# Two batches at a time by seven block products instead of eight, with x A^T as column-tiled float32 matmuls

## Chip, cores and metric

One NeuronCore of one Trainium2 chip. The metric is device time in microseconds of one execution, the median of the runs; lower is better.

## The reference

For each of 128 batches, with x of shape (128 batches, C = 128 channels, T = 1024), float32:

```python
w = weights[conditions]                          # (128, C, D): one 128x128 matrix per batch
x = x + einsum('bct,bcd->bdt', x, w)
H = einsum('btd,od->bto', x, W)                  # W: 1024x1024; here the "t" of x is the channel axis
xa = einsum('btd,brd->btr', x, A[adapter_idx])   # rank 16, 8 adapters
delta = einsum('btr,bor->bto', xa, Bm[adapter_idx]) * scalings[adapter_idx]
x = x + H + delta
```

The first line multiplies along the channels, the second along T, so their order can be exchanged: with Z = x (I + W^T) + s (x A^T) B^T, the output is (I + w)^T Z.

## The kernel before, in words

The engines' programs are written out by hand, each engine's list in its own block, and ordered by semaphores. A float32 value is split into a high part (rounded to float32r by a cast on ScalarE) and a low part (the difference, on VectorE, GpSimd for the 128x128 matrices); a product is then three matmuls: high x high, high x low, low x high.

The weights I + W^T stand split in `w_parts`, 8 blocks of 128 contraction rows, each row 1024 columns wide with 16 columns of A^T of the adapter on the left (for even batches) or on the right (for odd ones): 1040 columns, cut into pieces of 348, 348 and 344, one bank of PSUM each (`PIECES`, `z_ps`). A is so a part of the main stream. `main_product` (L225) runs for each k of 8 blocks 3 parts x 3 pieces = 72 matmuls a batch, the moving side being the weights, the stationary side a 128x128 block of x.

One batch behind runs the rest of a batch, put into the stream of the next one's main product: after block 0 `turn_xa` (L233) transposes the two parts of x A^T, after block 2 `low_rank_product` (L243) adds xa B^T from `b_stack` (all 8 adapters' B, selected by a register), and after block 5 `final_product` (L253 to L255) multiplies with (I + w), two halves of 512 columns, three matmuls each. In between ScalarE casts x (L305), wc (L309), xa (L313), Z (L319) and copies half of the output (L325); VectorE makes x_lo (L371), xa (L382, L386), z_lo (L395) and copies the other half (L403); GpSimd places A (L445, L446) and adds the identity and splits wc (L452, L455). SP issues all DMA: per batch one x of 512 KB, one wc of 64 KB, one store of 512 KB. At the start SP loads W in 8 pieces (L170), writes B's parts to a scratch in device memory (L186) and reads them back four times into `b_stack` (L191).

Of the kernel before, what the change touches and what calls it, by code (L numbers as in the profile page):

```python
# [5 lines left out]
F32 = mybir.dt.float32  # L6
# [5 lines left out]
SLOTS = 2  # L12


def bass_cond_then_lora(nc: bass.Bass, x_t, cond, adapter, cond_w, w_t, a_t, b_t, scalings, out):
# [9 lines left out]

# [3 lines left out]
    NA = scalings.shape[1]  # L33
    R = b_t.shape[0] // NA
    HALF = O // 2
    assert C == P and D == P and T == K * P and O == T and R == 16 and NA * R == P and B % 2 == 0


    ROW = R + O + R
    A_COLS = (0, R + O)  # L40

    PIECES = (((0, 348), (348, 348), (696, 344)), ((R, 348), (R + 348, 348), (R + 696, 344)))
    NP = len(PIECES[0])

    STEP = 32
    GROUPS = P // STEP
    B_TURN = 3

    LOW_RANK_AT, FINAL_AT = 2, 5
    LOW_RANK_AT_FIRST, FINAL_AT_FIRST = 5, 7  # L50

    def z_piece(slot, j):

        first, width = PIECES[slot][j]
        lo, hi = max(first, R), min(first + width, R + O)
        return lo - first, lo - R, hi - lo


    XA_BANK = (0, NP - 1)
    XA_AT = tuple(A_COLS[s] - PIECES[s][XA_BANK[s]][0] for s in range(SLOTS))  # L60

    with ExitStack() as ctx:
# [8 lines left out]


        x_raw = [sb(f"x_raw{s}", [P, K * C], F32) for s in range(SLOTS)]
        x_hi = [sb(f"x_hi{s}", [P, K * C], F32R) for s in range(SLOTS)]
        x_lo = [sb(f"x_lo{s}", [P, K * C], F32R) for s in range(SLOTS)]
        wc_raw = [sb(f"wc_raw{s}", [P, D], F32) for s in range(SLOTS)]
        wc_hi = [sb(f"wc_hi{s}", [P, D], F32R) for s in range(SLOTS)]
        wc_lo = [sb(f"wc_lo{s}", [P, D], F32R) for s in range(SLOTS)]
        scal_b = [sb(f"scal_b{s}", [P, 1], F32) for s in range(SLOTS)]
        out_sb = [sb(f"out_sb{s}", [P, O], F32) for s in range(SLOTS)]  # L80
        z_hi = sb("z_hi", [P, O], F32R)
        z_lo = sb("z_lo", [P, O], F32R)
        xa_parts = sb("xa_parts", [P, P], F32R)
        xa_t = sb("xa_t", [P, P], F32R)

        w_parts = sb("w_parts", [P, 2 * K, ROW], F32R)
        a_parts = sb("a_parts", [P, 2 * K, P], F32R)
        a_raw = sb("a_raw", [P, K, P], F32)
        w_raw = sb("w_raw", [P, K, O], F32)
        b_raw = sb("b_raw", [P, O], F32)  # L90
        b_parts = sb("b_parts", [P, 2, O], F32R)


        b_stack = sb("b_stack", [P, NA, O], F32R)
        b_scratch = nc.dram_tensor("b_scratch", (2, NA, R, O), F32).ap()
        scal = sb("scal", [P, NA], F32)
        ident = sb("ident", [P, P], F32)
        ident_r = sb("ident_r", [P, P], F32R)
        cond_sb = sb("cond_sb", [1, B], I32)
        adapter_sb = sb("adapter_sb", [1, B], I32)  # L100

        z_ps = [[psum(f"z_ps{s}_{j}") for j in range(NP)] for s in range(SLOTS)]
        out_ps = [psum(f"out_ps{h}") for h in range(2)]


        idx_loaded = sem("idx_loaded")
        x_loaded = [sem(f"x_loaded{s}") for s in range(SLOTS)]
        wc_loaded = [sem(f"wc_loaded{s}") for s in range(SLOTS)]
        stored = [sem(f"stored{s}") for s in range(SLOTS)]
        w_loaded = [sem(f"w_loaded{k}") for k in range(K)]  # L110
        a_loaded = sem("a_loaded")
        b_loaded = sem("b_loaded")
        scal_loaded = sem("scal_loaded")
        b_parts_saved = sem("b_parts_saved")
        b_stacked = sem("b_stacked")
# [3 lines left out]
        ident_r_ready = sem("ident_r_ready")  # L119
        b_cleared = sem("b_cleared")  # L120
        xa_cleared = sem("xa_cleared")
        w_eye_added = sem("w_eye_added")
        w_hi_ready = sem("w_hi_ready")
        w_lo_ready = sem("w_lo_ready")
        a_hi_ready = sem("a_hi_ready")
        a_lo_ready = sem("a_lo_ready")
        b_hi_ready = sem("b_hi_ready")
        b_lo_ready = sem("b_lo_ready")

        x_hi_ready = sem("x_hi_ready")  # L130
        x_lo_ready = sem("x_lo_ready")
        wc_eye_added = sem("wc_eye_added")
        wc_hi_ready = sem("wc_hi_ready")
        wc_lo_ready = sem("wc_lo_ready")
        a_slot_ready = sem("a_slot_ready")
        main_done = sem("main_done")
        xa_hi_ready = sem("xa_hi_ready")
        xa_ready = sem("xa_ready")
        xa_turned = sem("xa_turned")
        xa_t_ready = sem("xa_t_ready")  # L140
        z_done = sem("z_done")
        z_hi_ready = sem("z_hi_ready")
        z_lo_ready = sem("z_lo_ready")
# [7 lines left out]
        @block.sync  # L151
        def _(sp):
            def load_x(b, slot):
                sp.dma_start(x_raw[slot][:, :], x_t[bass.ds(b, 1), :, :, :].rearrange("b p k c -> (b p) (k c)")
                             ).then_inc(x_loaded[slot], 16)

            def load_wc(b, slot):
                c = sp.value_load(cond_sb[0:1, bass.ds(b, 1)], min_val=0, max_val=n_cond - 1)
                sp.dma_start(wc_raw[slot][:, :], cond_w[bass.ds(c, 1), :, :].rearrange("s c d -> (s c) d")
                             ).then_inc(wc_loaded[slot], 16)  # L160

            def store(b, slot):
                sp.wait_ge(out_act_ready, b + 1)
                sp.wait_ge(out_dve_ready, b + 1)
                sp.dma_start(out[bass.ds(b, 1), :, :].rearrange("b c t -> (b c) t"), out_sb[slot][:, :]
                             ).then_inc(stored[slot], 16)


            for k in range(K):
                sp.dma_start(w_raw[:, k, :], w_t[k * P:(k + 1) * P, :]).then_inc(w_loaded[k], 16)  # L170
                if k == 0:
                    sp.dma_start(a_raw[:, :, :], a_t.rearrange("(k p) m -> p k m", p=P)).then_inc(a_loaded, 16)
                    sp.dma_start(adapter_sb[:, :], adapter).then_inc(idx_loaded, 16)
                    sp.dma_start(scal[:, :], scalings.to_broadcast([P, NA])).then_inc(scal_loaded, 16)
                    load_x(0, 0)
                    sp.dma_start(cond_sb[:, :], cond).then_inc(idx_loaded, 16)
                if k == B_TURN - 1:
                    sp.dma_start(b_raw[:, :], b_t).then_inc(b_loaded, 16)
            load_x(1, 1)
            sp.wait_ge(idx_loaded, 32)  # L180
            load_wc(0, 0)
            load_wc(1, 1)

            sp.wait_ge(b_hi_ready, 1)
            sp.wait_ge(b_lo_ready, 1)
            sp.dma_start(b_scratch.rearrange("v a r o -> (a r) v o"), b_parts[:, :, :].bitcast(F32)  # L186
                         ).then_inc(b_parts_saved, 16)
            sp.wait_ge(b_parts_saved, 16)
            sp.wait_ge(b_cleared, NA)
            for g in range(GROUPS):  # L190
                sp.dma_start(b_stack[g * STEP:g * STEP + R, :, :].bitcast(F32),  # L191
                             b_scratch[g % 2].rearrange("a r o -> r a o")).then_inc(b_stacked, 16)

            def step(b, slot, first=False):
                sp.wait_ge(x_lo_ready, b + 1)
                load_x(b + 2, slot)
                sp.wait_ge(wc_lo_ready, b + 1)
                load_wc(b + 2, slot)
                if not first:
                    store(b - 1, 1 - slot)  # L200

            step(0, 0, first=True)
            with sp.Fori(0, (B - 4) // 2) as i:
                step(2 * i + 1, 1)
                step(2 * i + 2, 0)
            step(B - 3, 1)
            store(B - 3, 1)
            store(B - 2, 0)

            for h, ready in enumerate((out_act_ready, out_dve_ready)):  # L210
                o = slice(h * HALF, (h + 1) * HALF)
                sp.wait_ge(ready, B)
                sp.dma_start(out[B - 1, :, o], out_sb[1][:, o]).then_inc(stored[1], 16)
            sp.wait_ge(stored[0], 16 * (B // 2))
            sp.wait_ge(stored[1], 16 * (B // 2 + 1))
# [3 lines left out]
        def _(pe):  # L219
            def main_product(slot, k):  # L220

                t = slice(k * C, (k + 1) * C)
                for lhs, part, opens in ((x_hi, 0, k == 0), (x_hi, K, False), (x_lo, 0, False)):
                    for j, (c0, width) in enumerate(PIECES[slot]):
                        mm = nc.tensor.matmul(z_ps[slot][j][:, 0:width], lhs[slot][:, t],  # L225
                                              w_parts[:, part + k, c0:c0 + width],
                                              start=opens, stop=False, skip_group_check=True)
                return mm

            def turn_xa(b):  # L230

                pe.wait_ge(xa_ready, b + 1)
                nc.tensor.transpose(out_ps[0][:, 0:P].bitcast(F32R), xa_parts[:, :], ident_r[:, :]  # L233
# [288 lines left out]
```

## Time and profile before

| | |
|---|---|
| three runs | 1745.82, 1747.60, 1747.65 us, median 1747.6 |
| the profiled execution, from its first to its last instruction (span) | 1745.7 us |
| TensorE busy | 1714.7 us, 98% of the span |
| VectorE, ScalarE, GpSimd busy | 30%, 24%, 11% |
| DMA | 151.11 MB, mean 87 GB/s |

The span runs from the first to the last instruction; the runs above are device times of whole executions. Matmuls are pipelined: the duration of one in the profile is longer than the distance from one start to the next, and the distance is what a stream of them costs.

### The profile page before, as it was taken

How to read it: one execution, taken by the hardware profiler on the slowest of the kernel's cores; microseconds unless marked ns; L12 is line 12 of the kernel's file. 1: busy time of each engine (PE TensorE's matmuls, PEld its weight loads, DVE VectorE, ACT ScalarE, POOL GpSimd, SP SyncE). 2: the span in 40 equal slices, each digit the busy share in tenths (PEclk: the TensorE clock that was granted, in tenths of full speed). 3: DMA queues.
4: the chain of work that ended last, by engine and by line, in shares of the span. 5: the costliest groups of instructions: out<-in, count | busy, mean ns of one | idle time of the engine just before them, and what ended most of it. 6: DMA issues, size and time to landing. Idle time of an engine off the chain costs nothing.

```text
span 1745.7 us, 30788 instructions
## 1 busy us (share of the span) xinstructions
PE 1714.7 (98%) x10496; PEld 1678.2 (96%) x10497; DVE 528.2 (30%) x1163; ACT 413.3 (24%) x908; POOL 197.2 (11%) x535
## 2 busy tenths in 40 slices
PE   5899999999999999999999999999999999999998
PEld 5899999999999999999999999999999999999998
DVE  3332232333223322322332233223223322332232
ACT  3222222222222222222222222222222222222221
POOL 4010110011001101100110011011101100110110
PEclk9899999999999999999999999999999999999999
DMA  8322222222222222222222222222222222222221
GB/s 218 105 78 78 99 77 78 88 89 77 78 96 81 78 78 99 77 78 88 89 77 78 95 82 78 77 100 77 78 87 90 77 78 94 83 78 77 101 77 50
DMA packets 58779, 151.11 MB, mean 87 GB/s; under 512 B 6546, under 2 KB 23956, under 8 KB 58772
## 3 DMA queue, kind: packets, MB, share of 16 engines
q1 hardware_dynamic: 58772, 151.03, 25.4%
q8 instruction: 3, 0.05, 0.0%
q14 instruction: 4, 0.03, 0.0%
HBM read 82.84 MB, written 68.16 MB: 86 GB/s over the span
## 4 chain that ended last, share of the span: by engine, by line
PE 97%; DMA 2%; POOL 1%; SPq 0%; issue 0%; DVE 0%; ACT 0%; POOLq 0%
PE z_ps L225 83%; PE z_ps L243 3%; PE out_ps L254 3%; PE out_ps L253 3%; PE out_ps L255 3%; DMA b_stack<-b_scratch 1%; DMA w_raw<-w_t_dram 1%; PE out_ps L233 0%; POOL b_stack L475 0%; POOL w_raw L467 0%; POOL w_parts L446 0%; SPq L191 0%; SPq L170 0%; POOL scal_b L445 0%; DVE z_lo L395 0%
## 5 line engine op out<-in xcount | busy, mean ns | idle before, releaser
L225 PE MATMUL z_ps<-w_parts,x_hi 128*128 128x348 f32 (+1 forms) x6144 | 1148.5, 322 | 13.3 <-DVE x_lo L371 12.6
L225 PEld LDWEIGHTS z_ps<-w_parts,x_hi 128*128 128x128 f32 x6144 | 1002.8, 188 | 26.2 <-issue 12.3
L225 PE MATMUL z_ps<-w_parts,x_lo 128*128 128x348 f32 (+1 forms) x3072 | 651.4, 320 | 0.0
L225 PEld LDWEIGHTS z_ps<-w_parts,x_lo 128*128 128x128 f32 x3072 | 517.0, 188 | 0.0
L403 DVE COPY out_sb<-out_ps 128x512 f32<-128x512 f32 x128 | 88.6, 692 | 530.9 <-PE out_ps L255 530.9
L371 DVE TENSOR_TENSOR x_lo<-x_raw,x_hi 128x1024 fp32r<-128x1024 f32 x128 | 157.2, 1228 | 266.2 <-ACT x_hi L305 266.2
L395 DVE TENSOR_TENSOR z_lo<-z_ps,z_hi 128x348 fp32r<-128x348 f32 (+3 forms) x384 | 173.2, 507 | 138.7 <-ACT z_hi L319 138.7
L319 ACT CAST z_hi<-z_ps 128x348 fp32r<-128x348 f32 (+3 forms) x384 | 145.7, 453 | 233.9 <-PE z_ps L243 233.9
L325 ACT COPY out_sb<-out_ps 128x512 f32<-128x512 f32 x128 | 75.1, 587 | 505.8 <-PE out_ps L255 505.8
L313 ACT CAST xa_t<-out_ps 128x128 fp32r<-128x128 f32 x128 | 34.1, 267 | 558.0 <-PE out_ps L233 558.0
L445 POOL COPY scal_b<-scal 128x1 f32 x128 | 25.1, 196 | 1068.6 <-DVE xa_parts L386 1063.7
L305 ACT CAST x_hi<-x_raw 128x1024 fp32r<-128x1024 f32 x128 | 134.7, 1053 | 21.6 <-DMA x_raw<-x_t_dram 21.6
L382 DVE TENSOR_SCALAR xa_parts<-z_ps,scal_b 128x16 fp32r<-128x16 f32 x256 | 48.2, 230 | 266.1 <-PE z_ps L225 266.1
L455 POOL TENSOR_TENSOR wc_lo<-wc_raw,wc_hi 128x128 fp32r<-128x128 f32 x128 | 59.9, 468 | 459.0 <-ACT wc_hi L309 459.0
L253 PE MATMUL out_ps<-z_hi,wc_hi 128*128 128x512 f32 x256 | 100.7, 393 | 1.3 <-DVE z_lo L395 1.3
L254 PE MATMUL out_ps<-z_lo,wc_hi 128*128 128x512 f32 x256 | 101.1, 395 | 0.0
L255 PE MATMUL out_ps<-z_hi,wc_lo 128*128 128x512 f32 x256 | 100.6, 393 | 0.0
L243 PE MATMUL z_ps<-b_stack,xa_t 128*128 x384 | 81.4, 321 | 12.0 <-DMA b_stack<-b_scratch 11.5
L243 PEld LDWEIGHTS z_ps<-b_stack,xa_t 128*128 128x128 f32 x384 | 64.2, 189 | 12.5 <-issue 12.5
L452 POOL TENSOR_TENSOR wc_raw<-wc_raw,ident 128x128 f32<-128x128 f32 x128 | 59.3, 463 | 0.1
L255 PEld LDWEIGHTS out_ps<-z_hi,wc_lo 128*128 128x128 f32 x256 | 48.3, 189 | 10.6
L253 PEld LDWEIGHTS out_ps<-z_hi,wc_hi 128*128 128x128 f32 x256 | 48.3, 189 | 7.2 <-issue 1.6
(25 smaller groups left out, 276.2 us busy)
## 6 DMA issues: line engine op xcount, KB each, us to landing
x_raw<-x_t_dram SPq DMA_DIRECT2D x128, 512.0 KB, 3.7
out_dram<-out_sb SPq DMA_DIRECT2D x127, 512.0 KB, 2.9
wc_raw<-cond_w_dram SPq DMA_DIRECT2D x128, 64.0 KB, 1.7
w_raw<-w_t_dram SPq DMA_DIRECT2D x8, 512.0 KB, 9.5
b_stack<-b_scratch SPq DMA_DIRECT2D x4, 512.0 KB, 13.4
b_scratch<-b_parts SPq DMA_DIRECT2D x1, 1024.0 KB, 4.0
a_raw<-a_t_dram SPq DMA_DIRECT2D x1, 512.0 KB, 4.6
b_raw<-b_t_dram SPq DMA_DIRECT2D x1, 512.0 KB, 9.5
```

What stands on the lines that cost most here:

```text
L225: mm = nc.tensor.matmul(z_ps[slot][j][:, 0:width], lhs[slot][:, t], w_parts[:, part + k, c0:c0 + width], start=opens, stop=False, skip_gro ...
L243: nc.tensor.matmul(z_ps[slot][j][:, at:at + width], xa_t[:, :], rhs, start=False, stop=True, skip_group_check=True).then_inc(z_done, 1)
L253: nc.tensor.matmul(out_ps[h][:, :], wc_hi[slot][:, :], z_hi[:, o], start=True, stop=False)
L254: nc.tensor.matmul(out_ps[h][:, :], wc_hi[slot][:, :], z_lo[:, o], start=False, stop=False)
L255: nc.tensor.matmul(out_ps[h][:, :], wc_lo[slot][:, :], z_hi[:, o], start=False, stop=True).then_inc(final_done, 1)
L305: nc.scalar.copy(x_hi[slot][:, :], x_raw[slot][:, :]).then_inc(x_hi_ready, 1)
L319: nc.scalar.copy(z_hi[:, o0:o0 + width], z_ps[slot][j][:, at:at + width]).then_inc(z_hi_ready, 1)
L325: nc.scalar.copy(out_sb[slot][:, 0:HALF], out_ps[0][:, :]).then_inc(out_act_ready, 1)
L371: nc.vector.tensor_tensor(x_lo[slot][:, :], x_raw[slot][:, :], x_hi[slot][:, :].bitcast(F32), ALU.subtract).then_inc(x_lo_ready, 1)
L395: nc.vector.tensor_tensor(z_lo[:, o0:o0 + width], z_ps[slot][j][:, at:at + width], z_hi[:, o0:o0 + width].bitcast(F32), ALU.subtract).then ...
L403: nc.vector.tensor_copy(out_sb[slot][:, HALF:O], out_ps[1][:, :]).then_inc(out_dve_ready, 1)
L455: nc.gpsimd.tensor_tensor(wc_lo[slot][:, :], wc_raw[slot][:, :], wc_hi[slot][:, :].bitcast(F32), ALU.subtract).then_inc(wc_lo_ready, 1)
```

## The change

A pair of batches stands one above the other, its x is a 2 x 2 block matrix: rows A11, A12 are the two contraction halves of the even batch, A21, A22 of the odd one. I + W^T is a 2 x 2 block matrix too (`B11`, `B12`, `B21`, `B22`, each 512 x 512). Z = A B is computed by Winograd's form of Strassen's algorithm with 7 block products instead of 8: four sums of x per pair on GpSimd (`left_sums`), four sums of weights once at the start on VectorE (`right_sum`), and additions of the products, some by accumulation in PSUM, three by VectorE (`z_sum`) after ScalarE has copied an earlier product out (`take_m1`, `take_m5`, `take_u2`). A product is 4 blocks x 3 parts of 512 columns. x A^T is taken from the unsplit x by float32 matmuls with 32 columns of weights (A's 16 twice), which write 32 partitions each. A and B of the two adapters are fetched for each pair by DMA, A from its input, B from a scratch in device memory with the scaling already in it and the columns laid out as the half-columns of the sums need them.

The core of the diff, without declarations; the lines taken out are those of the kernel above:

```python
+    CHUNKS = ((0, 0), (1, 1), (0, 1), (1, 0))
+    Z11, Z22, Z12, Z21 = range(4)
...
+        RIGHT = (B11, T1, T2, B21, T3, B22, N4)
...
+        BANK = (0, 1, 0, 2, 0, 1, 0)
+        OPENS = (True, True, False, True, False, False, False)
...
+            def load_b(adapters, j):
+                rows = b_scratch[bass.ds(adapters[j], 1), :, :, j * HALF:j * HALF + O]
+                sp.dma_start(b_sel[j][:, :].bitcast(F32),
+                             rows.rearrange("a v r o -> a (v r) o").to_broadcast([4, 2 * R, O])
+                             ).then_inc(b_sel_loaded[j], 16)
...
+            load_w(0, B11, 0, 0)
+            load_x(0, 0)
...
+            load_w(1, B12, 0, HALF)
...
+            def step(p, slot, first=False, loads_x=True, loads=True):
+                if loads:
+                    conds, adapters = picks(p + 1)
...
+                    sp.wait_ge(out_act_ready, 2 * p)
+                    store(before1, Z22)
+                if loads_x:
+                    sp.wait_ge(x_lo_ready, 7 * p + 7)
+                    sp.wait_ge(xa_done, p + 1)
+                    load_x(p + 2, slot)
...
+                    load_a(adapters)
...
+                    sp.wait_ge(out_dve_ready, 2 * p)
+                    store(before, Z12)
+                    store(before1, Z21)
+                if loads:
+                    sp.wait_ge(wc_lo_ready, p + 1)
+                    load_wc(conds)
+                    sp.wait_ge(lr12_done, p + 1)
+                    load_b(adapters, 0)
+                sp.wait_ge(out_act_ready, 2 * p + 1)
+                store(row, Z11)
+                if loads:
+                    sp.wait_ge(prod_done, 7 * p + 7)
+                    load_b(adapters, 1)
...
+            def product_step(s, slot, k):
+                bank = (a_ps[slot], b_ps, c_ps)[BANK[s]]
                 t = slice(k * C, (k + 1) * C)
+                for lhs, v in ((x_hi, 0), (x_hi, 1), (x_lo, 0)):
+                    mm = nc.tensor.matmul(bank[:, :], lhs[s][:, t], w_parts[s][:, v, k, :],
+                                          start=OPENS[s] and k == 0 and v == 0 and lhs is x_hi,
+                                          stop=k == KH - 1 and lhs is x_lo, skip_group_check=True)
...
+            def xa_product(p, slot, nth):
+                pe.wait_ge(x_loaded[slot], 16 * (nth + 1))
+                pe.wait_ge(a_loaded, 32 * (p + 1))
+                for kk in range(KH):
+                    for g in range(4):
+                        j, k = g // 2, 2 * kk + g % 2
+                        mm = nc.tensor.matmul(xa_ps[32 * g:32 * (g + 1), 0:C], a_sel[j][:, k, :],
+                                              x_raw[slot][:, j, k * C:(k + 1) * C],
+                                              start=kk == 0, stop=kk == KH - 1, skip_group_check=True)
+                mm.then_inc(xa_done, 1)
+
+            def low_rank(bank, j, half):
+                return nc.tensor.matmul(bank[:, :], xa_t[j][:, :], b_sel[j][:, half * HALF:(half + 1) * HALF],
+                                        start=False, stop=True, skip_group_check=True)
...
+                product(0, final_z12)
...
+                xa_product(p, slot, nth)
...
+                product(1, final_z21)
+
+                pe.wait_ge(m1_ready, p + 1)
+                product(2)
+
+                product(3)
+                pe.wait_ge(xa_lo_ready, 2 * p + 2)
+                pe.wait_ge(b_sel_loaded[0], 16 * (p + 1))
+                low_rank(c_ps, 0, 0).then_inc(lr11_done, 1)
+
+                pe.wait_ge(u2_ready, p + 1)
+                pe.wait_ge(b_sel_loaded[1], 16 * (p + 1))
+                low_rank(a_ps[slot], 1, 0)
+                product(4)
+
+                pe.wait_ge(m5_ready, p + 1)
+                product(5, final_z11)
+                low_rank(b_ps, 0, 1).then_inc(lr12_done, 1)
+
+                pe.wait_ge(z_sum_ready, 3 * p + 2)
+                low_rank(a_ps[slot], 1, 1)
+                product(6, final_z22)
...
+            def step(p, slot, nth, next_nth, second=False, last=False):
+                z_high(p - 1, Z21, 1 - slot)
+                out_copy(p - 1, Z22, fresh=second)
+                x_high(6, p, slot, nth)
+                take_m1(p, slot)
...
+                    x_high(0, p + 1, 1 - slot, next_nth)
+                xa_high(p)
+                take_m5(p)
+                wc_high(p)
...
+                take_u2(p, slot)
...
+                z_high(p, Z11, slot)
...
+                z_high(p, Z22, slot)
...
+                z_high(p, Z12, slot)
+                out_copy(p, Z11)
...
+            w_low(0)
+            dve.wait_ge(w_loaded[1], 16)
+            right_sum(T1, B12, B11)
+            x_low(0, 0, 0)
+            w_low(1)
...
+            right_sum(T2, B22, T1)
+            x_low(1, 0, 0)
+            w_low(2)
+            x_low(2, 0, 0)
+            right_sum(T3, B22, B12)
+            xa_low(0)
+            w_low(3)
...
+            w_low(4)
+            x_low(3, 0, 0)
+            x_low(4, 0, 0)
+            z_sum(0, Z11, 0)
+            w_low(5)
+            right_sum(N4, B21, T2)
+            x_low(5, 0, 0)
+            z_low(0, Z11, 0)
+            z_sum(0, Z22, 0)
...
+            w_low(6)
+            x_low(6, 0, 0)
...
+            def step(p, slot, second=False, last=False):
+                x_low(5, p, slot)
+                z_low(p - 1, Z21, 1 - slot)
+                x_low(6, p, slot)
+                out_copy(p - 1, Z12, fresh=second)
...
+                    x_low(0, p + 1, 1 - slot)
+                xa_low(p)
+                out_copy(p - 1, Z21, fresh=second)
...
+                    x_low(1, p + 1, 1 - slot)
+                z_sum(p, Z11, slot)
...
+                    x_low(2, p + 1, 1 - slot)
+                z_low(p, Z11, slot)
+                z_sum(p, Z22, slot)
...
+            def step(p, slot, next_nth):
+                left_sums(p + 1, 1 - slot, next_nth)
+                wc_low(p)
+                wc_eye(p + 1)
```

A product waits for its x_lo; `mid`, the second argument, is a final product (three matmuls) put in after its second block. Each x_high of the next pair waits for the product of this pair that reads the same buffer.

## Rows read from the trace of the kernel before

**Rows 1.** Page part 1, busy time and share of the span

```profile
PE 1714.7 (98%) x10496; PEld 1678.2 (96%) x10497; DVE 528.2 (30%) x1163; ACT 413.3 (24%) x908; POOL 197.2 (11%) x535
```

**Rows 2.** Page part 4, the chain that ended last, by engine

```profile
PE 97%; DMA 2%; POOL 1%; SPq 0%; issue 0%; DVE 0%; ACT 0%; POOLq 0%
```

**Rows 3.** Busy time of each engine in a steady stretch

```profile
core 0: us, PE busy (x) PEld busy (x) DVE busy (x) ACT busy (x) POOL busy (x), PEclk, DMA share, GB/s
...
1000.00:1026.67 26.67, 26.67 (x166) 26.13 (x165) 8.05 (x19) 6.27 (x14) 2.83 (x8) 1.00 0.24 84
```

**Rows 4.** Chain in order of time: start us, us, what

```profile
60.25 4.28 PE z_ps L225 x27
...
1713.98 4.29 PE z_ps L225 x27
```

**Rows 5.** Timeline of one batch: start us, us, engine, line, operation

```profile
803.49 0.22 PE L233 MATMUL out_ps<-ident_r,xa_parts 128*128 128x128 f32 x1
...
803.55 1.17 PE L225 MATMUL z_ps<-w_parts,x_hi 128*128 128x348 f32 x6
...
811.21 0.39 PE L253 MATMUL out_ps<-z_hi,wc_hi 128*128 128x512 f32 x1
...
812.59 1.11 PE L225 MATMUL z_ps<-w_parts,x_hi 128*128 128x348 f32 x6
```

**Rows 6.** Groups by line and form: busy us, mean ns, idle before

```profile
L371 DVE TENSOR_TENSOR x_lo<-x_raw,x_hi 128x1024 fp32r<-128x1024 f32 x128 | 157.2, 1228 | 266.2 <-ACT x_hi L305 266.2
L305 ACT CAST x_hi<-x_raw 128x1024 fp32r<-128x1024 f32 x128 | 134.7, 1053 | 21.6 <-DMA x_raw<-x_t_dram 21.6
...
L253 PE MATMUL out_ps<-z_hi,wc_hi 128*128 128x512 f32 x256 | 100.7, 393 | 1.3 <-DVE z_lo L395 1.3
...
L395 DVE TENSOR_TENSOR z_lo<-z_ps,z_hi 128x348 fp32r<-128x348 f32 x192 | 93.2, 513 | 69.8 <-ACT z_hi L319 69.8
...
L325 ACT COPY out_sb<-out_ps 128x512 f32<-128x512 f32 x128 | 75.1, 587 | 505.8 <-PE out_ps L255 505.8
...
L452 POOL TENSOR_TENSOR wc_raw<-wc_raw,ident 128x128 f32<-128x128 f32 x128 | 59.3, 463 | 0.1
...
L253 PEld LDWEIGHTS out_ps<-z_hi,wc_hi 128*128 128x128 f32 x256 | 48.3, 189 | 7.2 <-issue 1.6
...
L309 ACT CAST wc_hi<-wc_raw 128x128 fp32r<-128x128 f32 x128 | 41.2, 322 | 1.9 <-POOL wc_raw L452 1.9
L313 ACT CAST xa_t<-out_ps 128x128 fp32r<-128x128 f32 x128 | 34.1, 267 | 558.0 <-PE out_ps L233 558.0
...
L233 PE MATMUL out_ps<-ident_r,xa_parts 128*128 128x128 f32 x128 | 28.4, 221 | 1.1 <-DVE xa_parts L386 1.0
...
L445 POOL COPY scal_b<-scal 128x1 f32 x128 | 25.1, 196 | 1068.6 <-DVE xa_parts L386 1063.7 <-DMA scal<-scalings_dram 4.9
L233 PEld LDWEIGHTS out_ps<-ident_r,xa_parts 128*128 128x128 f32 x128 | 17.9, 140 | 1.6 <-issue 1.6
```

**Rows 7.** Timeline of the start

```profile
0.78 0.39 SPq L170 DMA_DIRECT2D w_raw<-w_t_dram  x1
...
4.28 0.45 POOL L467 TENSOR_TENSOR w_raw<-w_raw,ident 128x128 f32<-128x128 f32 x1 [2.77 <-DMA w_raw<-w_t_dram]
...
12.61 2.07 PE L225 MATMUL z_ps<-w_parts,x_hi 128*128 128x348 f32 x6 [12.61 <-DVE x_lo L371]
...
14.48 1.07 PE L225 MATMUL z_ps<-w_parts,x_lo 128*128 128x348 f32 x3
```

**Rows 8.** Timeline of the end

```profile
1742.51 0.69 DVE L403 COPY out_sb<-out_ps 128x512 f32<-128x512 f32 x1 [2.67 <-PE out_ps L255]
```

**Rows 9.** Page part 6: DMA issues, KB each, us to landing

```profile
x_raw<-x_t_dram SPq DMA_DIRECT2D x128, 512.0 KB, 3.7
```

**Rows 10.** Instructions that write or read b_stack, from 20 to 60 us

```profile
L191 SPq DMA_DIRECT2D b_stack<-b_scratch x4: 344/423/431, 25.5 to 26.8; - x4
...
DMA to landing us min/median/max: 6.9/13.4/20.2
```

More of the change, by code:

```diff
@@ L32, in bass_cond_then_lora @@
     T, O = w_t.shape
[L33 to L60, printed above, removed]
+    NA, _, _, R2 = a_t.shape
+    R = R2 // 2
+    NP = B // 2
+    assert C == P and D == P and T == K * P and O == T and K == 2 * KH and O == 2 * HALF and NA * R == P
+    assert B % 4 == 0 and R2 == 32
+    CHUNKS = ((0, 0), (1, 1), (0, 1), (1, 0))
+    Z11, Z22, Z12, Z21 = range(4)
     with ExitStack() as ctx:
@@ L162, in store @@
[L162 to L178, printed above, removed]
@@ L194, in step, with picks @@
[L194 to L198, printed above, removed]
-                if not first:
-                    store(b - 1, 1 - slot)
+            def picks(p):
+                conds, adapters = (
+                    [sp.value_load(idx[0:1, bass.ds(2 * p + j, 1)], min_val=0, max_val=n - 1) for j in range(2)]
+                    for idx, n in ((cond_sb, n_cond), (adapter_sb, NA)))
+                return conds, adapters
@@ L202, in _ @@
             step(0, 0, first=True)
-            with sp.Fori(0, (B - 4) // 2) as i:
+            step(1, 1)
+            with sp.Fori(1, NP // 2 - 1) as i:
+                step(2 * i, 0)
                 step(2 * i + 1, 1)
[L205 to L213, printed above, removed]
@@ L214, in _ @@
-            sp.wait_ge(stored[0], 16 * (B // 2))
-            sp.wait_ge(stored[1], 16 * (B // 2 + 1))
+            step(NP - 2, 0, loads_x=False)
+            step(NP - 1, 1, loads_x=False, loads=False)
+            sp.wait_ge(out_act_ready, 2 * NP)
+            store(B - 1, Z22)
+            sp.wait_ge(out_dve_ready, 2 * NP - 1)
+            store(B - 2, Z12)
+            sp.wait_ge(out_dve_ready, 2 * NP)
+            store(B - 1, Z21)
+            for c in range(4):
+                sp.wait_ge(stored[c], 16 * NP)
@@ new lines, in step, with product, final_z12, final_z21 @@
+            def step(p, slot, nth, first=False, second=False):
+                def product(s, mid=None):
+                    pe.wait_ge(x_lo_ready, 7 * p + s + 1)
+                    if first:
+                        pe.wait_ge(w_lo_ready, s + 1)
+                    for k in range(KH):
+                        mm = product_step(s, slot, k)
+                        if k == KH - 1:
+                            mm.then_inc(prod_done, 1)
+                        if k == 1 and mid is not None:
+                            mid()
+                def final_z12():
+                    if not first:
+                        pe.wait_ge(out_act_ready, 2 * p - 1)
+                        final(p - 1, Z12)
+                def final_z21():
+                    if not first:
+                        pe.wait_ge(out_act_ready, 2 * p)
+                        final(p - 1, Z21)
+                def final_z11():
+                    pe.wait_ge(wc_lo_ready, p + 1)
+                    if not first:
+                        pe.wait_ge(out_dve_ready, 2 * p - 1)
+                    final(p, Z11)
+                def final_z22():
+                    if not first:
+                        pe.wait_ge(out_dve_ready, 2 * p)
+                    final(p, Z22)
+                if not first and not second:
+                    pe.wait_ge(z_lo_ready, 4 * p - 4)
+                product(0, final_z12)
+                if not first:
+                    pe.wait_ge(xa_lo_ready, 2 * p)
+                xa_product(p, slot, nth)
+                if not first:
+                    pe.wait_ge(z_sum_ready, 3 * p)
+                product(1, final_z21)
[15 more added lines that the diff above has]
+                product(6, final_z22)
@@ L440, in _ @@
+            step(NP - 2, 0)
+            step(NP - 1, 1, last=True)
+            z_low(NP - 1, Z21, 1)
+            out_copy(NP - 1, Z12)
+            out_copy(NP - 1, Z21)
         @block.gpsimd
         def _(pool):
[L442 to L447 removed]
@@ L492 @@
+            step(NP - 2, 0, NP // 2 - 1)
+            wc_low(NP - 1)
 _INS = ["x_t", "cond", "adapter", "cond_w", "w_t", "a_t", "b_t", "scalings"]
```

627 lines of the change are left out of this document (344 added, 283 removed).

## The prediction, made before the change was run

> **What bounds the kernel now.** I read the page's busy shares first, then the chain that ended last, then one steady stretch, then the start and the end. TensorE is busy 98% of the span and no other engine above 30% [rows 1]; the chain says the same, 97% of it runs over TensorE [rows 2]. In a steady 26.67 us TensorE is busy throughout at a granted clock of 1.00, the level of 2.4 GHz, with 166 matmuls that begin or end in it (a pair has 164), while VectorE works 8.05, ScalarE 6.27 and GpSimd 2.83 us and DMA is busy 24% [rows 3]. So a pair of batches costs what its matmuls cost, one behind the other. The chain's repeating piece starts at 60.25 and at 1713.98 us, 62 pairs apart [rows 4]: 1653.73 / 62 = 26.673 us a pair. What is left of the span, 1745.7 - 64 x 26.673 = 38.6 us, is start, first stalls and end.
>
> The timeline of one batch gives the prices of a matmul in the stream [rows 5]. Six 512-column matmuls fill 811.21 to 812.59: 0.230 us each. The 128-column one takes 803.49 to 803.55: 0.06 us. A pair has 150 of about 348 columns, 12 of 512 and 2 of 128, so the 348 ones take (26.673 - 2.76 - 0.12) / 150 = 0.1586 us. Their profiled durations (393 ns for 512 columns, 221 ns for 128) overlap the next one, and a weight load of 189 ns is hidden under each [rows 6]. By the column that is 0.456 ns at 348 columns and 0.449 ns at 512: wider pieces gain next to nothing, and what counts is columns streamed.
>
> **The change, in the steady state.** Removed per pair: all 164 matmuls above (26.67 us). Put in: 7 products x 4 blocks of the contraction x 3 parts = 84 matmuls of 512 columns, 4 low-rank ones and 12 final ones, also of 512: 100 x 0.230 = 23.00 us. Without x A^T that is 3.67 us a pair saved. The A product, until now 32 extra columns per row of weights in the main stream, becomes 16 matmuls of its own per pair, float32, each 32 columns of weights wide and 128 columns moved, in four column groups. This form is not in the trace, and it decides the case.
>
> Its bounds: from below, four side by side at the 0.06 us of the 128-column row, 4 x 0.06 = 0.24 us. From above, one after another with each weight load bare: 16 x (0.221 + 0.140) = 5.78 us, and 0.49 us of entry and exit, 6.27 us. Entry and exit I price as one emptying of the array before (393 - 230 = 0.163 us) and one weight load of 0.140 us, and one bare load of 0.189 us after: 0.49 us [rows 6]. Nothing in the trace shows such a switch, so it may be nothing; I take the whole, because shape and type differ from the neighbours on both sides. I take four rounds, each of four matmuls side by side, at a whole 128-column duration, because a round must follow its own group's last: 4 x 0.221 + 0.49 = 1.37 us. The order of issue goes round the four groups before it returns to one, and they write four separate quarters of the partitions; nothing orders them but issue. The pair then costs 23.00 + 1.37 = 24.37 us.
>
> The trace has only one mode of the array, and in it the loads of 189 ns hide under the matmuls [rows 3, 6]. The Trainium skill, TensorEngine Tiling (Array Packing), Key Properties, says that a change of the tiling mode drains the engine, and no run here shows it so far; with no drain the pair would cost 23.88 us, with it 24.37.
>
> What else sits on each engine, per pair, priced from [rows 6] by length (ScalarE (1053 - 322) / 896 = 0.816 ns and VectorE (1228 - 513) / 676 = 1.06 ns a column, so 0.635 and 0.69 us for 512; GpSimd (463 - 196) / 127 = 2.1 ns, 1.27 us):
> VectorE: 7 x_low, 3 sums, 4 z_low and 2 output copies, 16 x 0.69, and two xa_low of 128 columns, taken as 0.35: 11.7 us. ScalarE: 7 x_high and 3 z_high at 0.635, 3 takes, 1 z_high and 2 outputs at 0.587, wc 0.43, xa 0.53: 10.9 us. GpSimd: 4 left sums at 1.27, two identity adds at 0.463 and the wc part at 0.73: 6.7 us. All stay under half of 24.4 us, so I cost them at nothing; that holds while TensorE has other products to run during each hand-over. The tightest hand-overs, with 0.25 us for emptying and signal: U2 must be copied out after product 2, and is wanted after product 3 and a low-rank matmul, 2.76 + 0.23 = 2.99 us later; 0.25 + 0.587 leaves some 2 us. Z22's sum is wanted 3.7 us after product 4 and takes 0.94. Z12 needs a sum, a high and a low part, 0.25 + 0.69 + 0.635 + 0.69 and some signals, about 2.5 us of the 5.1 us until its final product. Losing one cover costs only its overrun, 63 times.
>
> SP's queue: per pair x is one 1 MB load, wc two, A two of 128 KB, B two of 512 KB, and four stores of 256 KB. SP waits in order, so a late B load holds the next store and the next x load; x has a whole pair to land. The last B load is issued after product 6 and wanted after products 0 to 3, two finals, x A^T and one low-rank matmul: 4 x 2.76 + 2 x 0.69 + 1.37 + 0.23 = 14.0 us. A 512 KB x load lands in 3.7 us [rows 9]; the four 512 KB loads of B from its scratch, queued together into 16 partitions each, took 6.9 to 20.2 us, 13.4 in the median [rows 10]. The new ones fill 128 partitions as x does, so I take 3.7, hidden.
>
> **Start and end.** Before, weights are first touched at 4.28 us and TensorE starts at 12.61 [rows 7]. The first touch came 3.5 us after the issue of 512 KB; the first quarter is now 1 MB, so I put it at about 6 us, an estimate. Then come four identity adds (1.85) and the high part of 2048 columns (1.89); VectorE starts at 9.74. Its list up to product 6 holds 7 low parts of weights and 4 right sums of 2048 columns (2.31 each), 7 x_low, the xa_low, 2 sums and a z_low: 25.41 + 4.83 + 0.70 + 2.07 = 33.0 us. In it it waits twice 1.20 us for the high part of a right sum that it has just made (1.89, less an x_low of 0.69), and 2.55 us for product 3 with its low-rank matmul. Followed in its order this lets product 0 begin at 15.1 us, 1 at 21.6, 2 at 25.8, 3 at 34.1, 5 at 43.3 and 6 at 47.7; with 2.76 + 0.69 step 0 ends at 51.2 us. A matmul of the array just started costs twice as much (six in 1.87 us after 12.61, 0.312 for 348 columns [rows 7]), so a product of step 0 may take 5.5 us; nearly all of that falls into the time that VectorE leaves, and I add nothing. Reaching B by scratch takes until about 35 us by GpSimd's prices, against 36.9 wanted; if GpSimd's 512-column add costs four 128-column ones (1.85 us), B is up to 8 us late, and this goes straight on the path. The end: high and low part of Z21, three matmuls at 0.46 us, a copy of 0.69, and the 2.5 us from the last copy's end to the span's [rows 8]: 6.5 us. So span = 51.2 + 6.5 + 63 x (pair) = 57.7 + 63 x 24.37 = 1593 us. The runs lie 0.1 to 1.9 us above the profiled span, their median 1.9: 1595 us.
>
> **The rivals.** Break-even is where 57.7 + 63 pairs make 1745.7, at 26.79 us a pair: the A product may cost 3.79 us.
> (1) The column groups do not run side by side: the change does not do what it says. 16 x 0.221 + 0.49 = 4.03 us, pair 27.03, span 1760.6, time 1762 (slower by 0.9%); with bare weight loads 6.27 us, 1903. For it: all matmuls in this trace pass the array one at a time. Against it: the 128-column row can repeat in 0.06 us, so even serial work might take 16 x 0.06 + 0.49 = 1.45. What the row shows is 0.06 us per 128 columns in the form for rounded operands. The Trainium skill, FP8 and Floating Point Precision, TensorE Precision Notes, says that true float32 takes four passes; as an estimate that is 4 x 0.06 = 0.24 us for one matmul, serial 16 x 0.24 + 0.49 = 4.33 us and a span of 1779, side by side 1.45 us and 1598. The skill's TensorE: Matmul & The Clock Gate, Measured speedup vs the span model, has three column tiles run 2.38 times as fast, which speaks against the serial form; no trace here shows it.
> (2) Half overlap, two groups at a time: 8 x 0.221 + 0.49 = 2.26 us, pair 25.26, 1651 us.
> (3) B's loads are as slow as the old ones: at 13.4 us plus 0.35 of issue they still fit in 14.0; at the 20.2 of the last one, 6.5 us are lost per pair, span 1593 + 63 x 6.5 = 2003. It decides from 13.7 us to landing. Against it: those were four queued together.
> (4) A hand-over overruns, or VectorE binds: it would need to be twice 11.7 us. An overrun of 1 us a pair gives 1658.
>
> **How the numbers follow.** Forecast, side by side (A product 0.24 to 1.9 us, 1524 to 1628): 0.62. Half overlap, up to 3.7 us (1628 to 1741): 0.16. Serial, at either price: 0.13. Slow B: 0.03. A hand-over: 0.06, two thirds of it still faster. The measurement of this kernel can tell about 0.2%, 3.5 us, from no change. Faster: 0.62 + 0.16 + 0.04 = 0.82; slower: 0.13 + 0.03 = 0.16; same 0.02. The range runs from the lower bound, 57.7 + 63 x 23.24 + 1.9 = 1524, up to 1710, which leaves out the serial, slow-B and the worst of the half-overlap cases, some 0.2. The forecast's own range is 1524 to 1628.
>
> **What would show it.** Right: a pair period near 24.4 us, product rows at 0.230 us start to start, an A row of about 1.4 us between products 0 and 1 with starts of four groups together, TensorE without waits in the loop, VectorE busy 11 to 12 us a pair, first product near 15 us and step 1 near 51. Wrong: 16 A matmuls spread over 4 us or more, a wait of TensorE on a B load, or a wait on VectorE or ScalarE at the same place in each pair.

## The result and the profile after

| | before | after |
|---|---|---|
| median of the runs | 1747.6 us | 1638.3 us (1632.1 to 1642.9, 4 runs) |
| ratio to before | | 0.9373, 95% interval 0.9348 to 0.9398 |
| profiled execution, span | 1745.7 us | 1633.0 us (its own time 1634.8) |

The change saves 6.3%, 109 us; 153 us were forecast (1595 us). The time lies in the range of 1524 to 1710, and 10 us above the forecast's own range of 1524 to 1628.

The page after, its parts 1 and 4 (the first line answers to [rows 1]; the chain, first by engine, then by line, to [rows 2]):

```profile
PE 1556.8 (95%) x8448; PEld 1252.9 (77%) x8448; DVE 902.1 (55%) x1163; ACT 627.8 (38%) x1224; POOL 522.1 (32%) x470
...
PE 62%; DMA 35%; POOL 1%; issue 1%; SPq 1%; DVE 0%; ACT 0%; DVEq 0%; POOLq 0%
DMA b_sel<-b_scratch 34%; PE a_ps L264 30%; PE b_ps L264 15%; PE c_ps L264 4%; PE a_ps L281 3%; PE out_ps L289 2%; PE out_ps L291 2%; PE out_ps L290 2%; PE xa_ps L275 2%; PE b_ps L281 1%; DMA b_scratch<-z_parts 1%; DMA cond_sb<-cond_dram 0%; POOL z_parts L677 0%; DMA arena<-w_t_dram 0%; PE c_ps L281 0%
```

TensorE is still 95% busy, which by itself says that all is well. The chain says otherwise: 97% ran over TensorE before [rows 2], now 62%, and 34% runs over one transfer, B's load from the scratch. A chain goes through a transfer only where something waited for its landing. The share is not what a faster load would save: 34% of the span are some 550 us, and the runs below get back 57. The list of waits names who did (engine, line, waited for: us in total, times, longest):

```profile
PE a_ps L281 <- DMA b_sel<-b_scratch: 31.7, 39, 4.1
...
PE c_ps L281 <- DMA b_sel<-b_scratch: 10.3, 1, 10.3
```

Before, TensorE was busy throughout the steady stretch [rows 3]. One steady pair in the timeline (start us, us, engine, line; the first two lines the issue of the last B load and the matmul before its reader, the third the reader):

```profile
796.08 0.59 SPq L167 DMA_DIRECT2D b_sel<-b_scratch  x1
...
809.20 0.39 PE L281 MATMUL c_ps<-b_sel,xa_t 128*128 128x512 f32 x1
809.85 0.47 PE L281 MATMUL a_ps<-b_sel,xa_t 128*128 128x512 f32 x1 [0.26 <-DMA b_sel<-b_scratch]
810.16 0.61 PE L264 MATMUL a_ps<-w_parts,x_hi 128*128 128x512 f32 x2
...
812.88 0.61 PE L264 MATMUL b_ps<-w_parts,x_hi 128*128 128x512 f32 x2
...
823.30 0.39 PE L264 MATMUL a_ps<-w_parts,x_lo 128*128 128x512 f32 x1
823.62 1.08 PE L275 MATMUL xa_ps<-arena,a_sel 128*32 128x128 f32 x32
824.63 0.73 PE L264 MATMUL b_ps<-w_parts,x_hi 128*128 128x512 f32 x2
...
826.12 0.39 PE L289 MATMUL out_ps<-z_parts,wc_hi 128*128 128x512 f32 x1
```

Three prices are to be read here. Twelve matmuls of 512 columns go from 810.16 to 812.88: 0.2267 us each. The A product: the matmul after 823.30 would have begun at 823.53, six matmuls (1.36 us) later it is 826.12, so the product and what it disturbs cost 826.12 - 823.53 - 1.36 = 1.23 us; it is 32 records for 16 matmuls. And B's reader starts 0.65 us after the matmul before it instead of 0.23: the load was issued at 796.08 and holds TensorE until 809.85, 13.8 us later. In the pairs without a wait the reader comes 13.35 us after the issue, in the others up to 16.1 us.

The pair's length from the A products of steps 1 and 63:

```profile
78.36 0.41 PE L275 MATMUL xa_ps<-arena,a_sel 128*32 128x128 f32 x6
...
1606.77 0.41 PE L275 MATMUL xa_ps<-arena,a_sel 128*32 128x128 f32 x5
```

(1606.77 - 78.36) / 62 = 24.65 us, against 26.67 before [rows 4]. 100 x 0.2267 + 1.23 = 23.90 us are work; the shortest pairs take just that. The other 0.75 us, 47 us over the 62 pairs, are the wait for B with what it costs to start again: some 36 us by which the reader comes late, and some 10 us behind it. Half of the 10 lie in three pairs with a long wait; one of them in the chain in order of time (start us, us, what):

```profile
276.89 15.31 DMA b_sel<-b_scratch
292.80 4.34 PE a_ps L264 x12
```

Here B's reader started at 292.34, 2.3 us after the matmul before it. The product behind it took 4.34 us instead of 2.72, at a mean granted clock of 0.61, so for most of it at the lower level, 1.2 GHz.

The rest of the 40 us between the forecast's span of 1593 and 1633 is the start:

| | forecast | measured | difference over the run |
|---|---|---|---|
| A product of step 1 begins | 51.2 + 2.76 + 0.69 = 54.65 | 78.36 | +23.7 |
| 62 pairs | 24.37 each | 24.65 each | +17.5 |
| from the last A product to the end | 27.4 | 26.2 | -1.2 |

The timeline of the start (the first two lines are VectorE's, then the first matmul of products 0, 1 and 3, then the first readers of B):

```profile
11.91 3.35 DVE L505 TENSOR_TENSOR arena<-arena 128x2048 f32<-128x2048 f32 x1
...
15.18 1.75 DVE L509 TENSOR_TENSOR x_lo<-x_raw,x_hi 128x512 fp32r<-128x512 f32 x1
...
16.99 1.22 PE L264 MATMUL a_ps<-w_parts,x_hi 128*128 128x512 f32 x2 [16.99 <-DVE x_lo L509]
...
26.09 0.73 PE L264 MATMUL b_ps<-w_parts,x_hi 128*128 128x512 f32 x2 [3.49 <-DVE x_lo L509]
...
41.28 1.22 PE L264 MATMUL c_ps<-w_parts,x_hi 128*128 128x512 f32 x2 [7.73 <-DVE x_lo L509]
...
56.03 0.76 PE L281 MATMUL c_ps<-b_sel,xa_t 128*128 128x512 f32 x1 [10.33 <-DMA b_sel<-b_scratch]
...
60.92 0.77 PE L281 MATMUL a_ps<-b_sel,xa_t 128*128 128x512 f32 x1 [4.13 <-DMA b_sel<-b_scratch]
```

Product 0 begins 1.9 us later than forecast, product 3 7.2 us later, and behind it stand two waits for B, 14.5 us together. A right sum takes 3.35 us where 2.31 was priced, an x_low 1.75 where 0.69 was.

### The profile page after: what moved, and what is told of

Read it like the earlier page. It is cut to its first block, busy times and chain, and to the rows that moved or that the text cites. A ratio compares the mean times of both kernels' runs of the same rounds, so it can differ in the third digit from the quotient of the medians.

```text
span 1633.0 us, 28238 instructions
## 1 busy us (share of the span) xinstructions
PE 1556.8 (95%) x8448; PEld 1252.9 (77%) x8448; DVE 902.1 (55%) x1163; ACT 627.8 (38%) x1224; POOL 522.1 (32%) x470
## 4 chain that ended last, share of the span: by engine, by line
PE 62%; DMA 35%; POOL 1%; issue 1%; SPq 1%; DVE 0%; ACT 0%; DVEq 0%; POOLq 0%
DMA b_sel<-b_scratch 34%; PE a_ps L264 30%; PE b_ps L264 15%; PE c_ps L264 4%; PE a_ps L281 3%; PE out_ps L289 2%; PE out_ps L291 2%; PE out_ps L290 2%; PE xa_ps L275 2%; PE b_ps L281 1%; DMA b_scratch<-z_parts 1%; DMA cond_sb<-cond_dram 0%; POOL z_parts L677 0%; DMA arena<-w_t_dram 0%; PE c_ps L281 0%
## 5 line engine op out<-in xcount | busy, mean ns | idle before, releaser
L264 PE MATMUL a_ps<-w_parts,x_hi 128*128 128x512 f32 x2048 | 637.9, 393 | 18.3 <-DVE x_lo L509 18.3
L264 PEld LDWEIGHTS a_ps<-w_parts,x_hi 128*128 128x128 f32 x2048 | 387.6, 189 | 97.7 <-DVE x_lo L509 19.0
L264 PE MATMUL a_ps<-w_parts,x_lo 128*128 128x512 f32 x1024 | 401.4, 392 | 0.0
L264 PE MATMUL b_ps<-w_parts,x_hi 128*128 128x512 f32 x1024 | 324.5, 398 | 3.5 <-DVE x_lo L509 3.5
L509 DVE TENSOR_TENSOR x_lo<-x_sum,x_hi 128x512 fp32r<-128x512 f32 x256 | 252.1, 985 | 131.2 <-ACT x_hi L391 131.2
L264 PEld LDWEIGHTS b_ps<-w_parts,x_hi 128*128 128x128 f32 x1024 | 188.0, 188 | 52.2 <-issue 12.5
L264 PEld LDWEIGHTS a_ps<-w_parts,x_lo 128*128 128x128 f32 x1024 | 194.4, 190 | 41.2
L264 PE MATMUL b_ps<-w_parts,x_lo 128*128 128x512 f32 x512 | 199.9, 390 | 0.0
L264 PE MATMUL c_ps<-w_parts,x_hi 128*128 128x512 f32 x512 | 158.8, 391 | 7.7 <-DVE x_lo L509 7.7
L391 ACT CAST x_hi<-x_sum 128x512 fp32r<-128x512 f32 x256 | 158.5, 620 | 0.0
## 6 DMA issues: line engine op xcount, KB each, us to landing
out_dram<-arena SPq DMA_DIRECT2D x256, 256.0 KB, 10.1
x_raw<-x_t_dram SPq DMA_DIRECT2D x32, 1024.0 KB, 11.7
```

What stands on the lines that cost most here:

```text
L264: mm = nc.tensor.matmul(bank[:, :], lhs[s][:, t], w_parts[s][:, v, k, :], start=OPENS[s] and k == 0 and v == 0 and lhs is x_hi, stop=k == ...
L391: nc.scalar.copy(x_hi[s][:, :], left(s, slot)).then_inc(x_hi_ready, 1)
L509: nc.vector.tensor_tensor(x_lo[s][:, :], left(s, slot), x_hi[s][:, :].bitcast(F32), ALU.subtract).then_inc(x_lo_ready, 1)
```

## The experiments

The open question was why a B load of 512 KB lands after some 13.7 us, when an x load of that size landed in 3.7 [rows 9]. Theory 1: the load keeps few of the 16 DMA engines at work, because its outermost dimension is the repetition by 4. For it speaks the busy share of the DMA engines after (stretch, busy time of the five engines, granted clock, DMA share, GB/s), first with only B loads and one store under way, then with the x load:

```profile
797.00:800.00 3.00, 3.00 (x39) 2.34 (x41) 2.48 (x3) 1.27 (x4) 1.29 (x1) 1.00 0.25 86
801.00:809.00 8.00, 8.00 (x37) 6.59 (x36) 2.24 (x5) 2.52 (x5) 0.74 (x1) 1.00 0.97 233
```

A quarter of the engines busy, 86 GB/s, with two loads under way. The rivals: reading the same 32 rows four times over is slow however it is issued (theory 2); or the load is merely issued too late.

**Four loads for one.**

```diff
-                sp.dma_start(b_sel[j][:, :].bitcast(F32),
-                             rows.rearrange("a v r o -> a (v r) o").to_broadcast([4, 2 * R, O])
-                             ).then_inc(b_sel_loaded[j], 16)
+                for q in range(4):
+                    sp.dma_start(b_sel[j][2 * R * q:2 * R * (q + 1), :].bitcast(F32),
+                                 rows.rearrange("a v r o -> (a v r) o")).then_inc(b_sel_loaded[j], 16)
```

> Each B load is issued as four loads of 32 partitions instead of one whose outermost dimension is 4. Theory 1 (the one load keeps only a few of the 16 DMA engines at work): the B loads land in 4 to 6 us instead of 13.7, TensorE no longer waits for them in the loop, the pair falls from 24.65 to about 23.9 us, 62 x 0.76 = 47 us, and some 10 us of the first wait go as well: about 1580 us. Theory 2 (reading the same 32 rows of the scratch four times is slow however it is issued): landing stays near 13.7 us and the time near 1638.

Measured: 1580.8 us (1580.2 to 1581.4), ratio 0.9049 to the kernel before, interval 0.9034 to 0.9065. Same bytes, same rows, same moment. The DMA issues of its page (issues, KB each, us to landing), the four issues of one B load, a stretch in which they move, and its A products of steps 1 and 63:

```profile
b_sel<-b_scratch SPq DMA_DIRECT2D x512, 128.0 KB, 2.5
```

```profile
785.39 1.72 SPq L168 DMA_DIRECT2D b_sel<-b_scratch  x4
```

```profile
787.00:788.50 1.50, 1.50 (x8) 0.99 (x6) 1.24 (x2) 0.00 (x0) 0.00 (x0) 1.00 0.84 246
```

```profile
71.54 0.43 PE L275 MATMUL xa_ps<-arena,a_sel 128*32 128x128 f32 x8
...
1553.34 0.43 PE L275 MATMUL xa_ps<-arena,a_sel 128*32 128x128 f32 x8
```

Each of the four lands 2.5 us after its issue, the last of the 512 KB some 3.9 us after the first issue (median of all), with 84% of the engines busy at 246 GB/s; a pair takes (1553.34 - 71.54) / 62 = 23.90 us, each the same: theory 2 falls. The edit changes the outermost dimension and the number of loads at once, so by itself it does not tell which of them counts. The trace of the kernel after speaks for the dimension: a load reports its landing by updates of a semaphore, and a B load makes 5 of them (320 for 64 loads), a write of B's parts to the scratch, with an outermost dimension of 8, makes 9 (54 for 6), an x load, with 128, makes 16. Each of the four loads, with 32, makes 16 too. So theory 1 holds. The x load lands in 6.2 instead of 11.7 us and the stores in 2.6 instead of 10.1, so they too had been held up by the few engines. This version beats both kernels.

**The load earlier.** A signal on the second low-rank matmul of the second batch, and the load waits for that instead of for product 6:

```diff
-                low_rank(a_ps[slot], 1, 1)
+                low_rank(a_ps[slot], 1, 1).then_inc(lr22_done, 1)
...
-                    sp.wait_ge(prod_done, 7 * p + 7)
+                    sp.wait_ge(lr22_done, p + 1)
```

(and `load_b(adapters, 1)` moves ahead of the store of Z11).

> The load of the second batch's B is issued as soon as its last reader (the second low-rank matmul, before product 6) is done, not after product 6: 3.4 us sooner. Both theories, if what is lost in the loop is the lateness of this load: nearly all waits of the loop go, pair 23.9 to 24.1 us, start unchanged, about 1595 to 1605 us. If the loss in the loop were shared bandwidth and not this load's deadline, the pair stays near 24.6 and the time near 1635.

Measured: 1599.9 us (1597.1 to 1605.7), ratio 0.9155 (0.9139 to 0.9170). A products at 78.66 and 1577.59 us: 24.18 us a pair: 23.90 in most, 30.21 in the first and up to 25.6 in some others. So the loop's loss was this load's deadline; with slow loads it is met mostly, not always, and the start is as it was.

**Both.**

> Both edits. Theory 1: no more than four loads alone, about 1580 us, because the wait of the loop is gone already. Theory 2: as the early load alone, about 1600 us.

Measured: 1580.7 us (1580.2 to 1581.5), ratio 0.9051 (0.9036 to 0.9066): no more than the four loads alone, as theory 1 had it.

**An eighth product.** The first four blocks of `product(3)` are issued twice:

```diff
+                    if s == 3:
+                        for k in range(KH):
+                            product_step(s, slot, k)
                     for k in range(KH):
                         mm = product_step(s, slot, k)
```

> Product 3 is computed twice for every pair (the second pass overwrites the first), so 12 matmuls more, 2.72 us, as an eighth product would cost. If the wait for B is a deadline, B has 2.72 us more and the wait goes: pair 23.89 + 2.72 = 26.6 us, time 1638 - 47 + 64 x 2.72 = 1765 us. If the loss per pair is a fixed one (bandwidth, or the matmuls themselves), pair 24.65 + 2.72 = 27.4 us, time about 1812 us.

Measured: 1762.2 us (1761.1 to 1764.8), ratio 1.0087 (1.0070 to 1.0104) to the kernel before. A products at 78.60 and 1732.90 us, 26.68 us a pair on average, 26.62 in every pair but the first: 23.90 + 2.72, with no wait for B after the first pair. The deadline holds again. With eight products' matmuls the kernel is 0.9% slower than before: the gain stands on the one product that is not made, 64 x 2.72 = 174 us of TensorE's work.

**The A product.** The question is whether the four column groups run side by side (theory A) or each matmul is bound by its own issue (theory B). Three kernels on top of the four loads. First, the 16 matmuls issued twice, the first time into unused columns of the bank; second, the same, but the additional ones all into partitions 0 to 31; third, the original 16, group after group.

```diff
+                        nc.tensor.matmul(xa_ps[32 * g:32 * (g + 1), C:2 * C], a_sel[j][:, k, :],
+                                         x_raw[slot][:, j, k * C:(k + 1) * C],
+                                         start=kk == 0, stop=kk == KH - 1, skip_group_check=True)
```

```diff
+                        nc.tensor.matmul(xa_ps[0:32, C:2 * C], a_sel[j][:, k, :],
+                                         x_raw[slot][:, j, k * C:(k + 1) * C],
+                                         start=kk == 0 and g == 0, stop=kk == KH - 1 and g == 3, skip_group_check=True)
```

```diff
-                for kk in range(KH):
-                    for g in range(4):
+                for g in range(4):
+                    for kk in range(KH):
```

> On top of the four B loads: the 16 float32 matmuls of x A^T are issued twice for each pair, first into unused columns of the same bank, in the same four column groups in turn. Theory A (the four groups work side by side): as much again as the first time without entry and exit, about 1.0 us a pair, pair 24.9, about 1645 us. Theory B (one after another, each bound by its own issue): the same here, 1.0 us.

> On top of the four B loads: the same 16 additional float32 matmuls, but all into the first 32 partitions, so in one column group. Theory A (side by side only across groups): each of the 32 passes streams its 128 columns alone, 0.06 us at least and 0.27 us if each must end before the next: 1.9 to 8.7 us a pair more, 1703 us or above. Theory B (bound by issue): 1.0 us more, as with the four groups, about 1645 us.

> On top of the four B loads: the same 16 float32 matmuls as before, but group after group instead of round the four groups. Theory A: neighbours in the stream now share a group, the A product costs 1.9 us or more instead of 1.0, pair 24.8 or above, about 1640 us or above. Theory B: no change, 1580 us.

Measured, in this order: 1635.9, 1800.6 and 1668.3 us; pairs of 24.77, 27.37 and 25.29 us. Their timelines, one stretch each (in the first, L275 are the additional ones, L281 the original):

```profile
813.43 1.08 PE L275 MATMUL xa_ps<-arena,a_sel 128*32 128x128 f32 x32
814.33 1.06 PE L281 MATMUL xa_ps<-arena,a_sel 128*32 128x128 f32 x32
```

```profile
811.84 3.57 PE L275 MATMUL xa_ps<-x_raw,a_sel 128*32 128x128 f32 x31
```

```profile
803.87 2.46 PE L275 MATMUL xa_ps<-x_raw,a_sel 128*32 128x128 f32 x32
806.27 0.73 PE L264 MATMUL b_ps<-w_parts,x_hi 128*128 128x512 f32 x2
```

Over the 23.90 us of the four loads the 16 additional matmuls cost 0.87 us round the four groups and 3.47 us in one group: 27 ns and 108 ns a record, a ratio of 4.0. So the four groups work side by side completely, and theory B falls. Group after group the product takes 1.39 us more than in turn: the order of issue is part of the price. A one-group A product would cost 1.23 - 0.87 + 3.47 = 3.83 us instead of 1.23; that price was not run by itself.

**The sums of x on VectorE.** `left_sums` moves from GpSimd's list to VectorE's, behind `x_low(5)`.

```diff
-                left_sums(p + 1, 1 - slot, next_nth)
                 wc_low(p)
...
                 x_low(5, p, slot)
+                if not last:
+                    left_sums(p + 1, 1 - slot, next_nth)
```

> On top of the four B loads: the four sums of x are made by VectorE instead of GpSimd. Theory (VectorE and GpSimd slow each other when both work on SBUF, which made the low parts of summed blocks 0.98 us long instead of 0.69, and the sums at the start 3.3 instead of 2.3): the low parts fall to about 0.69 to 0.72 us, GpSimd's loop work to about 2 us a pair; the pair stays at 23.90 us because all of this is hidden. At the start VectorE has 2.8 us more work but shorter sums: 1575 to 1583 us. Rival (the low parts of summed blocks are long by themselves): they stay at 0.98 us.

Measured: 1581.0 us (1579.4 to 1581.6), ratio 0.9050 (0.9037 to 0.9062), no different from the four loads. The low parts of summed and of unsummed blocks: summed ones in the kernel after the change, both with the four loads alone (the next two lines), both here:

```profile
L509 DVE TENSOR_TENSOR x_lo<-x_sum,x_hi 128x512 fp32r<-128x512 f32 x256 | 252.1, 985 | 131.2 <-ACT x_hi L391 131.2
...
L509 DVE TENSOR_TENSOR x_lo<-x_sum,x_hi 128x512 fp32r<-128x512 f32 x256 | 189.3, 740 | 131.2 <-ACT x_hi L391 131.2
L509 DVE TENSOR_TENSOR x_lo<-x_raw,x_hi 128x512 fp32r<-128x512 f32 x96 | 80.4, 837 | 57.6 <-ACT x_hi L391 57.6
...
L523 DVE TENSOR_TENSOR x_lo<-x_sum,x_hi 128x512 fp32r<-128x512 f32 x256 | 191.3, 748 | 143.7 <-ACT x_hi L391 143.7
L523 DVE TENSOR_TENSOR x_lo<-x_raw,x_hi 128x512 fp32r<-128x512 f32 x96 | 66.8, 696 | 16.8 <-ACT x_hi L391 16.8
```

The four loads alone had already brought the summed blocks from 985 to 740 ns, because GpSimd's sums then fall at other times of the pair: behind the first 90 us, 122 of some 245 ran beside such a sum after the change, 22 with the four loads. With the sums on VectorE they take 748. So the mean on which the expectation went tells nothing here. The unsummed blocks do: 837 ns become 696, the price of a low part alone. GpSimd's work in a pair falls from 8.1 to 2.65 us; a sum takes 0.69 us on VectorE. At the start the first right sum falls from 3.35 to 2.28 us and product 0 begins at 16.06 instead of 16.74. So VectorE had been held up by GpSimd's sums. But the second right sum still waits for GpSimd, and the time does not move.

**Weights first.** SP issues all quarters of W and B's rows ahead of its wait for the indices; then the same with the sums on VectorE.

```diff
-            sp.wait_ge(idx_loaded, 32)
-            conds, adapters = picks(0)
-            load_a(adapters)
             load_w(2, B22, KH, HALF)
...
             load_w(3, B21, KH, 0)
+            sp.wait_ge(idx_loaded, 32)
+            conds, adapters = picks(0)
+            load_a(adapters)
```

> On top of the four B loads: at the start all quarters of W and B's rows are issued before SP waits for the indices; so far the third quarter was issued at 12.3 us, behind that wait, and the second sum of weights waited for it until 21.8. Theory (the start is late because this quarter is): the second sum begins 3 to 5 us sooner, product 1 near 22 us instead of 26, the wait for B at the start gets shorter by as much; loop unchanged at 23.90; 1575 to 1578 us. Rival (VectorE's own list at the start binds, slowed by GpSimd): product 3 and the time stay within 1 us, 1580 us.

> The same with the sums of x on VectorE, so that GpSimd gets to B's rows sooner. Theory: no wait for B at the start any more (4.5 us), product 1 near 20 us, 1570 to 1575 us. Rival: as without, 1576 to 1580 us, because VectorE has 2.8 us more to do.

Measured: 1581.7 us (1580.7 to 1582.0) and 1580.6 us (1577.8 to 1581.8); ratios 0.9053 (0.9041 to 0.9065) and 0.9048 (0.9035 to 0.9060). Both theories fell. With the weights first the second right sum begins at 21.84 us, no sooner than with the four loads alone (21.57): GpSimd gets to the identity of that quarter only at 18.06, behind its sums of x. With both edits it begins at 19.70, product 1 at 23.88 and the A product of step 1 at 67.14 instead of 71.54 (68.84 with the sums on VectorE alone), with 4.6 us of waits for B still there; but the medians of the runs don't tell the two kernels apart. How the start's remaining 17 us over the forecast (71.54 against 54.65) divide between VectorE's long instructions, B's way through GpSimd and the remaining wait for B of some 4.5 us stays open.

## Why the prediction was right and where it was wrong

- **TensorE's stream sets the pair.** Right: the loop is 23.90 us wherever B is in time, whatever VectorE, GpSimd and SP do (sums on VectorE, early load). 0.230 us a matmul was 1.4% too much (0.2267).
- **The A product, the term that decided the case.** Right in mechanism and size: 1.37 us forecast, 1.23 measured. Side by side was assumed and is now shown (27 against 108 ns); four rounds were put at 4 x 0.221 = 0.88 us and took 0.87; entry and exit at 0.49 took 1.23 - 0.87 = 0.36 us. Of the Trainium skill's rules, the four passes of true float32 (FP8 and Floating Point Precision, TensorE Precision Notes) agree with the trace: two records per matmul, 108 ns each in one group, 0.217 us for 128 columns, 3.6 times the 0.06 us of [rows 5]. The column tiles running together (TensorE: Matmul & The Clock Gate, Measured speedup vs the span model) agree too; here the gain is 4.0 for four.
- **B's loads hidden at 3.7 us.** Here it failed. The prediction reasoned that "the new ones fill 128 partitions as x does", looked at the destination and not at the outermost dimension of the source, and took x's landing. It measured some 13.7 us, up to 16 in single pairs, against a deadline of 13.35 us that had been put at 14.0. That is just the point from which rival (3) was said to decide, so the loop loses 0.75 us a pair and not the 6.5 of that rival. A wait of TensorE on a B load was one of the prediction's signs of being wrong, and it came. Rival (3) had been given 0.03; that the median lies in the band of rival (2) is chance, since half overlap did not occur. The Trainium skill, DMA: Bandwidth & Descriptors, Rules for kernel authors, says that an outermost dimension smaller than 16, such as a leading repetition, confines a transfer to that many engines; 25% of the engines busy, and a landing after 2.5 us for each of the four loads, whose dimension is 32, agree with it.
- **The hand-overs.** Right: no wait of TensorE on VectorE or ScalarE in the loop.
- **VectorE, ScalarE, GpSimd per pair.** 11.7, 10.9 and 6.7 us forecast; some 13.5, 9.6 and 8 measured with the four loads. ScalarE was priced too high, the two others too low because each was priced alone. It cost nothing in the loop.
- **The start.** Mis-sized: step 1's A product at 78.36 us instead of 54.65. B's loads account for 6.8 us of it (71.54 with four loads), the rest stands above. The bound of 8 us that the prediction named for a late B was too small and was not put into the sum.
- **The end.** 26.2 us from the last A product, 27.4 forecast. The terms listed for the end add up to 5.9 us, not to 6.5; with 5.9 the forecast would have been 26.8.

## What to carry to other kernels

Price a transfer by how many engines its outermost dimension can use, not by its bytes and its destination: the same 512 KB took some 13.7 us in one load and 3.9 us in four. Where an engine shows 95% busy, read the chain that ended last for what is between its work. And when work is moved to an idle engine, ask which instructions of its neighbour it will lengthen, above all at a start that hangs on that neighbour.

## What the runs showed of the hardware

VectorE instructions with two operands in SBUF last longer while GpSimd works on SBUF. In the kernel after the change a low part that takes 0.69 us alone took 1.77 while GpSimd made a sum:

```profile
794.70 1.75 POOL L636 TENSOR_TENSOR x_sum<-arena 128x512 f32<-128x512 f32 x1
795.22 1.77 DVE L509 TENSOR_TENSOR x_lo<-x_sum,x_hi 128x512 fp32r<-128x512 f32 x1
...
800.47 0.69 DVE L509 TENSOR_TENSOR x_lo<-arena,x_hi 128x512 fp32r<-128x512 f32 x1 [0.95 <-ACT x_hi L391]
```

GpSimd's sum ends at 796.45; the low part begun at 795.22 ends at 796.99, 0.54 us after it, though its work is 0.69. The Trainium skill, SBUF — State Buffer, in "SBUF: two separate sides", says that such a VectorE instruction and a GpSimd one that reads SBUF take turns at a shared port pair and don't share it. The trace agrees that the one is held until the other is through: its excess of 1.08 us is most of the 1.23 us for which the two overlap.

A transfer on few engines also delays those that use all: with B's loads on all engines x's 1 MB landed in 6.2 instead of 11.7 us.
